# Degree count of a graph network: the high one-hot digit built by VectorE alone instead of by three engines

### What does this kernel compute?

```python
# inside a graph convolution
deg = jax.ops.segment_sum(jnp.ones_like(dst, dtype=x.dtype), dst, num_segments=n)
dinv = jnp.where(deg > 0, jax.lax.rsqrt(deg), 0.0)
norm = dinv[src] * dinv[dst]
out = jax.ops.segment_sum(h[src] * norm[:, None], dst, num_segments=n) + b
...
x = _layernorm(x + _L0_gnn_ref(...))   # four convolutions
x = _layernorm(x + _L1_gnn_ref(...))   # edge network, sums at both ends
x = _layernorm(x + _L2_gnn_ref(...))   # two convolutions
x = _layernorm(x + _L3_gnn_ref(...))   # three weighted sums with batch norm
```

### Which lines change?

All 14 columns of the high digit of the destinations are now built by VectorE in one equality of 128x1372 elements. GpSimd's subtraction and ScalarE's two activations are gone, and TensorE waits for VectorE's one-hots alone. The low digit, the products and all else stay.

```diff
-HI_POOL = 10
...
-            pool.wait_ge(keys_ready, 1)
-            with pool.Fori(0, G // 2) as i:
-                for h in range(2):
-                    pool.wait_ge(hot_used, i * 2 + h + 1)
-                    pool.sem_inc(pool_go, 1)
-                    nc.gpsimd.tensor_tensor(
-                        hot_hi[:, h, 0:HI_POOL], iota_h[:, 0:J].unsqueeze(1).to_broadcast([P, HI_POOL, J]),
-                        dst_hi[:, bass.ds((i * 2 + h) * U, HI_POOL)].unsqueeze(2).to_broadcast([P, HI_POOL, J]),
-                        ALU.subtract).then_inc(distance_ready, 1)
...
                     pe.wait_ge(hot_ready, i * 2 + h + 1)
-                    pe.wait_ge(hi_ready, i * 2 + h + 1)
...
-            with act.Fori(0, G // 2) as i:
-                for h in range(2):
-                    act.wait_ge(distance_ready, i * 2 + h + 1)
-                    act.sem_inc(act_go, 1)
-                    nc.scalar.activation(hot_hi[:, h, 0:HI_POOL], hot_hi[:, h, 0:HI_POOL], ACT.Abs).then_inc(length_ready, 1)
-                    act.wait_ge(length_ready, i * 2 + h + 1)
-                    act.sem_inc(act_go, 1)
-                    nc.scalar.activation(hot_hi[:, h, 0:HI_POOL], hot_hi[:, h, 0:HI_POOL], ACT.Relu, bias=ones[:, 0:1],
-                                         scale=-1.0).then_inc(hi_ready, 1)
...
-            v.sem_inc(keys_ready, 2)
+            v.sem_inc(keys_ready, 1)
...
                     hot(hot_lo[:, h], dst_lo, bass.ds((i * 2 + h) * U, U), U, P)
-                    hot(hot_hi[:, h, HI_POOL:U], dst_hi, bass.ds((i * 2 + h) * U + HI_POOL, U - HI_POOL), U - HI_POOL, J).then_inc(hot_ready, 1)
+                    hot(hot_hi[:, h], dst_hi, bass.ds((i * 2 + h) * U, U), U, J).then_inc(hot_ready, 1)
```

More of the change, by code:

```diff
@@ L224, in gnn_program @@
         hot_ready, hot_used = sem("hot_ready"), sem("hot_used")
-        distance_ready, length_ready, hi_ready = sem("distance_ready"), sem("length_ready"), sem("hi_ready")
         keys_ready = sem("keys_ready")
```

### Where does the old version spend its time?

How to read it: one execution, slowest core, us unless ns; L and a number is a source line. 1 busy time by engine, 2 the same in 40 slices (tenths; PEclk the granted TensorE clock), 3 DMA queues, 4 the chain that set the end, 5 groups by cost and what they waited for, 6 DMA issues and landing times.

```text
span 26065.2 us, 138620 instructions
## 1 busy us (share of the span) xinstructions
PE 2075.6 (8%) x10124; PEld 1661.3 (6%) x10124; DVE 8965.9 (34%) x27437; ACT 1241.7 (5%) x1659; POOL 19049.5 (73%) x18455
## 2 busy tenths in 40 slices
PE   2000100000100021111111200010010001001001
PEld 2000100000000021111111200010010000001001
DVE  8444222222222245555555422222223322332333
ACT  4000000000000001111111000000000000000000
POOL 4777677777677778888888567767757776776775
PEclk9999999999999985555555555555555555555555
DMA  2111122222211134444444411111111111111111
GB/s 107 48 49 48 57 78 78 69 78 78 66 49 52 52 88 101 101 100 99 100 99 99 134 52 52 52 45 52 52 38 53 52 50 47 52 52 45 52 53 42
DMA packets 1143021, 1743.19 MB, mean 67 GB/s; under 512 B 390042, under 2 KB 609060, under 8 KB 1142801
## 3 DMA queue, kind: packets, MB, share of 16 engines
q0 software_dynamic: 763520, 710.75, 14.1%
q1 hardware_dynamic: 379456, 1032.02, 11.0%
HBM read 868.05 MB, written 876.33 MB: 67 GB/s over the span
## 4 chain that ended last, share of the span: by engine, by line
POOL 64%; issue 25%; DVE 4%; PE 3%; DMA 1%; ACT 1%; POOLq 1%; DVEq 0%; SPq 0%; ACTq 0%
POOL rows L470 51%; POOL by_src L519 8%; POOL rows L505 4%; POOL agg L494 1%; DVE big L1039 1%; PE ps_main L682 1%; PE ps_out L697 1%; DMA agg<-partial,nidx 0%; PE ps_main L676 0%; DMA by_src<-big,add_idx 0%; PE ps_out L708 0%; DVE big L1363 0%; DVE own L1363 0%; PE ps_main L774 0%; DVE big L1370 0%
## 5 line engine op out<-in xcount | busy, mean ns | idle before, releaser
L470 POOL DMA_INDIRECT rows<-table,idx x14112 | 13564.0, 961 | 4736.9 <-issue 4736.9
L1151 DVE SCALAR_TENSOR_TENSOR rows<-rows,mask_g 128x64 f32<-128x64 f32 x14112 | 4025.8, 285 | 9292.3 <-DMA rows<-table,idx 7301.2
L519 POOL DMA_INDIRECT by_src<-big,add_idx x1568 | 2559.4, 1632 | 489.8 <-issue 469.6
L505 POOL DMA_INDIRECT rows<-table_s,idx x1568 | 1641.6, 1047 | 477.9 <-issue 471.2
L1146 DVE TENSOR_TENSOR rows<-rows,edge_w 128x896 f32<-128x896 f32 x336 | 367.1, 1092 | 3333.6 <-DMA rows<-table,idx 3333.6
L663 PE MATMUL ps_last<-rows,chain 128*128 128x64 f32 x18 | 6.2, 446 | 16033.2 <-DVEq L1155 16033.2
L494 POOL DMA_INDIRECT agg<-partial,nidx x882 | 857.3, 972 | 537.6 <-issue 324.3
L750 PE MATMUL ps_main<-big,own 128*128 128x128 f32 x3136 | 727.9, 426 | 4417.6 <-ACT big L887 4417.6
L663 PEld LDWEIGHTS ps_last<-rows,chain 128*128 128x128 f32 x18 | 4.5, 313 | 16034.6 <-DVEq L1155 16034.6
L750 PEld LDWEIGHTS ps_main<-big,own 128*128 128x128 f32 x3136 | 679.4, 329 | 4466.1 <-issue 4466.1
L816 ACT COPY carry_rows<-ps_last 128x64 f32<-128x64 f32 x9 | 1.9, 212 | 18202.0 <-PE ps_last L663 18202.0
(11 more groups left out here) (189 smaller groups left out, 5180.9 us busy)
## 6 DMA issues: line engine op xcount, KB each, us to landing
partial<-rows SPq DMA_DIRECT2D x1008, 448.0 KB, 2.5
rows<-table,idx POOLq DMA_INDIRECT x14112
fill_t<-zeros SPq DMA_DIRECT2D x224, 448.0 KB, 3.3
big<-sorted_src_row SPq DMA_DIRECT2D x196, 512.0 KB, 4.6
big<-fill_t SPq DMA_DIRECT2D x196, 512.0 KB, 5.6
partial<-own SPq DMA_DIRECT2D x196, 512.0 KB, 2.8
by_src<-zeros SPq DMA_DIRECT2D x112, 448.0 KB, 4.7
big<-by_src SPq DMA_DIRECT2D x112, 448.0 KB
```

The costliest lines, as they stand in the source:

```text
L470: pool.indirect_dma_start(out=rows[:, s, u * F:(u + 1) * F], out_offset=None, in_=table, in_offset=bass.IndirectOffsetOnAxis(ap=idx[:, s, ...
L505: pool.indirect_dma_start(out=rows_s[:, h, u * H:(u + 1) * H], out_offset=None, in_=table_s, in_offset=bass.IndirectOffsetOnAxis(ap=idx1[: ...
L519: pool.indirect_dma_start(out=by_src[u], out_offset=bass.IndirectOffsetOnAxis(ap=add_idx[:, h, u:u + 1], axis=0), in_=merged[:, h, u * H:( ...
L1151: step.up(nc.vector.scalar_tensor_tensor(rows[:, s, u * F:(u + 1) * F], before, mask_g[:, s, u:u + 1], rows[:, s, u * F:(u + 1) * F], ALU. ...
```

### How long did it take before?

| What | Value |
| --- | --- |
| Time, median of 3 runs | 26126.78 us (26118.35 to 26145.95) |
| Profiled execution | 26067.06 us, span 26065.2 us |
| GpSimd (POOL) busy | 19049.5 us, 73% of the span |
| VectorE (DVE) busy | 8965.9 us, 34% |
| TensorE (PE) busy | 2075.6 us, 8% |
| ScalarE (ACT) busy | 1241.7 us, 5% |
| First instruction of the gathers (line 470) | 525.02 us from the start |

### What was predicted before the run?

The prediction took VectorE to bound the destination count and a group to fall from 4.04 us to 3456 ns, saving 58 to 65 us over 112 groups. It forecast 26064 us, range 26040 to 26090.

### Faster or slower?

About level: a run takes 0.32% less time than it did.

The changed kernel took 26038.86 us (median of 7 runs, 26014.09 to 26058.96); the kernel before, in the same comparison, 26118.35 us (7 runs, 26097.65 to 26145.95). The ratio is 0.9968, 95% interval [0.9956, 0.9979]: faster by 0.32%, or about 84 us, with 55 to 115 us inside the interval; the two medians lie 79.5 us apart.

A forecast was written before the change was run, and what follows sets the result against it.

The forecast's parts named there:

- the count lies alone on the path: Degree count over destinations: nothing can be gathered before the degrees are known; 452.3 us for 112 groups.
- what its loop saves reaches the end whole: Destination count to kernel end: the first gather follows the count, so the loop's 58 to 65 us shortens the whole kernel.
- the excess on the small piece: Destination count, VectorE's 128x392 high-digit remainder: about 1.6 us of its 2165 ns is VectorE held by GpSimd's piece.
- VectorE sets the pace: Destination count: VectorE's low digit and high-digit remainder, together 4.19 us per group, set the 4.04 us pace.
- TensorE's products: Destination count: TensorE's 14 matmuls per group stay behind two buffers and do not bound it.
- a group would cost 3456 to 3520 ns: Destination count after the change: 2026 + 1580 - 150 = 3456 ns, or 3.52 us as the source count's pair.
- The upper saving: Destination count: 0.58 us less per group, 65 us over 112 groups, from a group of 3456 ns.
- the lower: Destination count: 0.52 us less per group, 58 us over 112 groups, from the source count's pair at 3.52 us.
- The other side: Destination count: excess stays with the high digit, group about 5.05 us, kernel about 113 us longer; slower by over 0.2%: 0.03.
- the sum of base and saving: Whole kernel: 62.8 us off 26126.78 us, giving 26064 us, 0.24% less.
- work behind the first gather: Kernel after the destination count: the phases behind the count are untouched by the change.

### Why was the prediction right in its mechanism and too narrow in its range?

**The main cause.** The kernel became faster because GpSimd's subtraction no longer holds VectorE while it builds the high digit. Before, that subtraction (1911 ns per group, 128x980, two SBUF inputs) held VectorE's equality on the remaining 128x392: it took 2165 ns, and 555 ns in the one group of the count where GpSimd was silent beside it. The whole high digit on VectorE alone takes 1580 ns. GpSimd's help took 1580 - 555 = 1025 ns of work off VectorE and cost it 2165 - 555 = 1610 ns of waiting. The difference, 585 ns over 112 groups, is 66 us; the traces show 67.8 us in the loop and 66.9 us at the first gather. Giving the changed kernel the same GpSimd subtraction back, with a result that nobody reads, stretched the high digit from 1580 to 3186 ns and made it slower than the kernel before, 26226 against 26090 us side by side. A GpSimd fill that only writes (1378 ns per group, under the same release) left the high digit at 1571 ns. The Trainium skill, "SBUF — State Buffer", section "Who interferes with whom", states that a VectorE instruction with two SBUF inputs contends with a GpSimd instruction that reads SBUF and not with one that only writes it; the two runs agree, with 3186 against 1571 ns. The fill differs from the subtraction in operation, type and length as well, so these runs alone don't isolate the reads.

**That the count lies alone on the path, and that what its loop saves reaches the end whole: right as far as the first gather, and within the scatter at the end.** The first gather moved from 525.02 to 458.15 us. With GpSimd's idle subtraction it moved the other way, to 641.45 us, and the whole time rose with it (ratio 1.0053 to the kernel before, interval 1.0037 to 1.0068, where 116 us of 26090 make 1.0045). The two traced executions of before and after differ at the end by 28 us only, as the one that was traced of before took 26067.06 us, 51 us under the median of that kernel's seven runs.

**That the excess on the small piece is VectorE being held by GpSimd: right,** by the trace (VectorE's piece ended 0.42 us after GpSimd's in every group but the last, where GpSimd was silent and the piece took 555 ns) and by the idle subtraction.

**That VectorE sets the pace: half right.** VectorE's records fill the stretch without a gap, but for about 1.6 us of each 4.04 us group the engine stood inside a record. The pace was that of a ring: GpSimd's 1.90 us, VectorE's 0.42 us once free, 0.15 us to TensorE, 1.30 us of products, 0.27 us back to GpSimd. TensorE's products, which the prediction set aside as no bound, were a link of it; in the changed kernel they are none, as TensorE stands still for 2.13 us before each group until VectorE is done. The sum of the prediction went through all the same, because it took the unheld length of the high digit, 1580 ns, from the later count over sources, where GpSimd does not subtract. The same ring foretold the group time with the idle subtraction: 1.90 us of GpSimd, 1.47 us of VectorE once free and the same 1.72 us through TensorE and back make 5.1 us, against 5.06 measured.

**That a group would cost 3456 to 3520 ns, a saving of 58 to 65 us: slightly too little.** The group took 3433 ns and the saving was 67.8 us. The upper saving, from the two single records less their overlap, was the better one; the lower took the span of one pair of one-hots, 3.52 us, for the distance from pair to pair, and neighbouring pairs overlap too.

**The other side, that the excess of 1.6 us stays with the high digit and a group takes 5.05 us (26240 us), did not come.** Without GpSimd's subtraction the record is 1580 ns. With the subtraction running idle beside it, the group did take 5.06 us.

**The step that failed is the sum of base and saving, and the range of 26040 to 26090 us around it, which was too narrow.** The prediction took 62.8 us off 26126.78 us. The measured 26038.86 us is 25.1 us less than the 26064 us that this gave, in three parts. The base was 8.4 us too high: 26126.78 us was a median of three runs, and with four more it was 26118.35 us. The saving was 4.1 us too small, 66.9 us at the first gather. The largest part, 12.6 us between the medians, is work behind the first gather, which the prediction took as untouched. Its cause stays open. It is no larger than the scatter: 66.9 us alone lie inside the comparison's interval of 55 to 115 us, and in a second sample of the change, with ScalarE's steps put back for nothing, the ratio was 0.9976, about 63 us, interval 37 to 91. Five traces don't show a shorter later part either. From the first gather to the end it took 25540 us in the kernel before, 25579 us in the changed one, 25584 us with GpSimd's idle subtraction, 25564 us with the fill and 25571 us with ScalarE's idle steps. That is 44 us of scatter, in no order that follows the shift. What makes the later part scatter was not tried.

A range of 50 us could not hold such a time safely: the seven runs of the changed kernel lie 45 us apart, three of them inside the range and four below it, and the kernel before came to 26118.35 us in one comparison and 26090.13 us, over twelve runs, in the next. That the median missed the range by 1 us and not by more, or fell inside, is chance.

### What carries over to other kernels?

Work handed to a second engine to relieve VectorE is worth the time it takes off VectorE less the time it holds VectorE, and both can be read in a trace: compare the record of the shortened instruction with that of the same form where the other engine is silent. An engine that shows as busy without a gap can still be waiting inside its records; a small shape with a long mean is the sign. Before setting a range, look at how far the unchanged kernel's own runs lie apart: here its medians over three and over twelve runs lay 37 us apart, over half of what the loop saved.

### What did the runs show of the hardware?

- In these traces a VectorE equality of two SBUF inputs does not run beside a GpSimd subtraction of two SBUF inputs that started 0.14 us before it: it ends 0.42 us (128x392) or 1.44 us (128x1372) after GpSimd's end, 0.13 and 0.14 us less than its unheld length of 555 and 1580 ns. GpSimd's record stayed at 1.90 us.
- GpSimd can be the one that waits. At the start of the count of the kernel before, VectorE's low digit began 0.02 us after GpSimd's first piece and took 3684 ns; GpSimd's second piece, begun at 40.74 us while that record was open (38.98 to 42.66 us), took 3602 ns.
- Beside a GpSimd fill the same equality (128x1372) took 1571 ns, and 1580 ns in the changed kernel, where GpSimd and ScalarE are silent; beside ScalarE's Abs and Relu (1020 and 1112 ns) it took 1571 ns too.
- The waiting locked itself into step: released by TensorE's end, GpSimd started about 0.14 us ahead of the high digit in 110 of 112 groups, so the hold was met each time, in the kernel before and with the idle subtraction alike.
- GpSimd took 1911 ns for 980 elements per partition, 1.95 ns each; VectorE took 1580 ns for 1372, 1.15 ns each.
